# Eight-core decoder kernel: order of the fold matmuls inside two kinds of job, and one accumulation group per bank

**Trace summary.** The page is one execution under the profiler, slowest core; times in us unless marked ns, Lnnn a source line. Parts: engine busy times, 40 slices in busy tenths (PEclk is TensorE's granted clock), DMA queues, the critical chain, the costliest instruction groups (busy, mean ns, idle before and its releaser), DMA issues. The chain is left out here.

```text
span 762.9 us, 16561 instructions; the slowest of 8 cores (747.1 to 762.9 us)
## 1 busy us (share of the span) xinstructions
PE 670.9 (88%) x6804; PEld 511.8 (67%) x6804; DVE 436.5 (57%) x935; ACT 338.5 (44%) x779; POOL 186.4 (24%) x189
## 2 busy tenths in 40 slices
PE   2968988898898888899998679999999997878998
PEld 2747776677776777678796355565656696645675
DVE  1678776877968768644354476666566235452111
ACT  2845742347335542422322366666566313452221
POOL 1013004510343005521223033333323101331121
PEclk9999999999999989968879699999999998799999
DMA  6060020303011020814400720000000089001700
GB/s 208 17 214 2 22 93 1 114 2 114 1 48 67 3 85 1 259 35 130 114 1 1 302 71 1 1 1 1 1 1 1 1 286 397 4 1 48 263 0 8
DMA packets 11163, 55.71 MB, mean 73 GB/s; under 512 B 2576, under 2 KB 4240, under 8 KB 6864
## 3 DMA queue, kind: packets, MB, share of 16 engines
q1 hardware_dynamic: 10944, 54.39, 20.8%
q10 hardware_dynamic: 144, 0.26, 0.1%
HBM read 54.46 MB, written 0.13 MB: 72 GB/s over the span
## 5 line engine op out<-in xcount | busy, mean ns | idle before, releaser
L1169 DVE SCALAR_TENSOR_TENSOR dn_ct<-dn_raw,dn_cw,dn_ct 128x256 f32<-128x256 f32 x192 | 88.4, 526 | 1.9 <-ACT dn_ct L988 1.7
L1652 POOL TENSOR_SCALAR mla_prob<-mla_prob,mla_rec 128x1601 f32<-128x1601 f32 x32 | 51.4, 1605 | 120.5 <-DVE mla_rec L1724 120.5
L709 PE MATMUL bank<-xnT,dn_w 128*128 128x256 f32 x256 | 64.6, 405 | 7.4 <-DMA dn_w<-in_dn_w 4.5
L1700 DVE TENSOR_REDUCE mla_nh<-bank 128x1 f32<-128x800 f32 x64 | 60.5, 986 | 11.4 <-PE bank L1582 11.2
L709 PEld LDWEIGHTS bank<-xnT,dn_w 128*128 128x128 f32 x256 | 49.9, 202 | 16.2 <-DMA dn_w<-in_dn_w 4.7
L1582 PE MATMUL bank<-mla_rot,mla_q 64*128 64x400 f32 (+1 forms) x256 | 56.4, 548 | 2.4 <-DVE mla_q L1570 1.6
L1676 ACT ACTIVATE mla_prob<-bank,mla_nm 128x800 f32<-128x800 f32 x32 | 29.8, 930 | 56.7 <-DVE mla_nm L1703 56.7
L1616 PE MATMUL bank<-mla_PT,mla_kv 128*64 128x256 f32 (+1 forms) x416 | 51.1, 386 | 2.0 <-ACT mla_cT L1664 2.0
L1598 PE MATMUL bank<-ident,mla_prob 128*128 128x128 f32 x384 | 48.0, 273 | 2.2 <-DVE mla_PT L1713 2.2
L1133 POOL TENSOR_TENSOR dn_R<-dn_vp,dn_ks 128x512 f32<-128x512 f32 x8 | 10.0, 1267 | 152.6 <-DVE dn_ks L1270 152.6
L1616 PEld LDWEIGHTS bank<-mla_PT,mla_kv 128*64 128x64 f32 (+1 forms) x416 | 28.4, 136 | 27.4 <-issue 11.6
(11 more groups left out here) (278 smaller groups left out, 1403.1 us busy)
## 6 DMA issues: line engine op xcount, KB each, us to landing
moe_ring<-in_m_w SPq DMA_DIRECT2D x16, 1152.0 KB, 15.0
dn_w<-in_dn_w SPq DMA_DIRECT2D x4, 2048.0 KB, 10.2
dn_wz<-in_dn_wz SPq DMA_DIRECT2D x4, 1024.0 KB, 8.1
dn_wo<-in_dn_wo SPq DMA_DIRECT2D x4, 1024.0 KB, 7.8
fold_square<-in_mla_square SPq DMA_DIRECT2D x4, 768.0 KB, 5.2
fold_wide<-in_mla_wide SPq DMA_DIRECT2D x4, 640.0 KB, 4.2
fold_low<-in_mla_low SPq DMA_DIRECT2D x1, 1536.0 KB, 7.2
ffn_gate<-in_f_gate SPq DMA_DIRECT2D x1, 1024.0 KB, 6.1
```

The costliest lines, as they stand in the source:

```text
L709: last = nc.tensor.matmul(m.bank[:, bank, SEQ * a:SEQ * a + SEQ], w[:, k, 2 * hf + a, HW * ch:HW * ch + HW], m.xnT[:, k, :], start=(k == 0 ...
L1169: t.scalar_tensor_tensor(out=ct[s][:, ch, j], in0=raw[:, ch, j, i:i + SEQ], scalar=cw[s][:, j, ch, i:i + 1], in1=ct[s][:, ch, j], op0=ALU. ...
L1652: self.nc.gpsimd.tensor_scalar(self.prob[:, u % 2, :], self.prob[:, u % 2, :], self.rec[:, u % 2:u % 2 + 1], 1.0, ALU.mult, ALU.mult).then ...
L1700: nc.vector.tensor_reduce(self.nh[:, u % 2, half:half + 1], m.bank[:, 2 * half:2 * half + 2, 0:width], mybir.AxisListType.XY, ALU.max, neg ...
```

**Old kernel.**

| what | value |
|---|---|
| median of the runs | 766.98 us |
| the profiled execution, its own time | 764.65 us |
| its span on the slowest core (core 3) | 762.9 us |
| TensorE busy (PE) | 670.9 us, 88% |
| TensorE weight loads (PEld) | 511.8 us, 67% |
| VectorE, ScalarE, GpSimd busy | 436.5, 338.5, 186.4 us |
| `f1` and `f2` jobs | the first starts at 324.80 us, the last at about 399 us |
| PE's waits for other engines, 322 to 420 us | 4.1 us in 8 waits |

**Computes.**

```python
q_hk = (hidden_q @ Wq.T).reshape(b, s, H, K)             # H=16 heads, K=128
q_big = jnp.einsum('bshk,hkq->bshq', q_hk, w_kc_q)       # 192 wide
q_r = jnp.einsum('bshq,hqr->bhsr', q_big, W_qr)          # 64 wide
k_r = jnp.einsum('bld,hdr->bhlr', kv_rope, W_kr)
scores = jnp.einsum('bhsr,bhlr->bhsl', q_r, k_r)
attn = jax.nn.softmax(scores, axis=-1)
ctx_c = jnp.einsum('bhsl,bld->bhsd', attn, kv_rope)
ctx_lat = jnp.einsum('bhsd,hkd->bshk', ctx_c, w_kc_kv)
out = ctx_lat.reshape(b, s, H * K) @ Wo.T
```

**Patch.** In `f1`, the four matmuls with a 64x128 stationary tile now come first, then the four with a 64x64 one; before they alternated. In `f2`, the four with a 128x128 stationary tile come first, then the four with a 64x128 one. The bank of `f2` is one accumulation group: `start` is set on its first matmul and `stop` on its last, where before each head had its own pair. The number of matmuls, their operands and the jobs' places stay.

```diff
         if kind == "f1":
             pe.wait_ge(self.s_low, 16)
             for i, h, c in heads:
-                wqr, wkr = self.lowpart(i, h, 0, CQ), self.lowpart(i, h, CQ, L)
-                nc.tensor.matmul(m.bank[:, bank, L * c:L * c + L], wqr[:, 0:P], wkr, start=True, stop=True)
-                last = nc.tensor.matmul(m.bank[self.rows(i), bank, 4 * L + L * c:5 * L + L * c], wqr[:, P:CQ], wkr,
+                nc.tensor.matmul(m.bank[:, bank, L * c:L * c + L], self.lowpart(i, h, 0, CQ)[:, 0:P],
+                                 self.lowpart(i, h, CQ, L), start=True, stop=True)
+            for i, h, c in heads:
+                last = nc.tensor.matmul(m.bank[self.rows(i), bank, 4 * L + L * c:5 * L + L * c],
+                                        self.lowpart(i, h, 0, CQ)[:, P:CQ], self.lowpart(i, h, CQ, L),
                                         start=True, stop=True)
...
             for i, h, c in heads:
                 nc.tensor.matmul(m.bank[:, bank, L * c:L * c + L], self.squarepart(i, h, 0, KW), self.f1A[:, c, :],
-                                 start=True, stop=False)
+                                 start=(c == 0), stop=False)
+            for i, h, c in heads:
                 last = nc.tensor.matmul(m.bank[:, bank, L * c:L * c + L], self.lowpart(i, h, CQ + L, KW),
-                                        self.f1B[self.rows(i), c, :], start=False, stop=True)
+                                        self.f1B[self.rows(i), c, :], start=False, stop=(c == 3))
```

**After the run.** The edit saved 1.3% of the run time.

The kernel takes 756.38 us (median of five runs, lowest 754.67), against 766.98 us before. The ratio is 0.9866 with a 95% interval of 0.9835 to 0.9898: 10.3 us less, worked out from the ratio. The profiled execution took 754.79 us; its slowest core, core 0, spans 753.0 us. TensorE is busy for 658.4 us (87%) instead of 670.9. VectorE (436.6), ScalarE (338.1) and GpSimd (185.8) are as before. The instructions are 16,561 in both.

What follows compares the result with a forecast made beforehand. The prediction took TensorE to bound the last delta round. Eight fold jobs at 0.8 us make 6.4 us, nearly all reaching the end; 6 us off 766.98 gives 761.0 us, range 756.5 to 765.8.

Steps and rivals of the forecast that it cites:

- That TensorE bounds the stage: Last delta round, where the fold jobs stand: TensorE busy for all of 330 to 340 us, so shorter jobs shorten the stage.
- 0.12 us per change of shape, 0.8 us a job, 6.4 us in eight jobs: In f1 and f2: each change of tile shape costs 0.12 us; grouping removes six or seven per f2, 6.4 us in all.
- the next weight load is kept from hiding behind the running matmul: In f1 and f2: the claimed reason why a change of tile shape costs 0.12 us.
- The single accumulation group costs nothing: In f2: one accumulation group changes no count of instructions and should cost nothing.
- Where the clock is down, a little more: Fold jobs at a lowered clock (0.67 in one stretch) take longer and may give back a little more; no size given.
- the opposite one: Denser TensorE work lowers the clock: twenty microseconds more at 1.2 GHz add 10 us against 6.4 saved, 770.6 us.
- Little turns into waits: Behind the first fills and the last f2, TensorE comes later than its data, so nearly all the saving reaches the end.

**Why the prediction was right in direction and short in size.**

The kernel went from 766.98 to 756.38 us, 10.3 us less by the ratio, where 6 us less were forecast. The main cause is that TensorE no longer changes the shape of its stationary tile from one matmul to the next in eight fold jobs. At full clock an f1 job fell from 2.46 to 1.63 us and the last f2 job from 2.80 to 1.96 us; the other f2 jobs by 0.83 to 0.90 us; four of each make 6.7 us. They lie in a stage (from the first f1 to the first transpose of the output part) where TensorE was busy for 77.0 of 78.8 us. A second part, 6.2 us less of TensorE's time in the profiled executions, came through TensorE's clock, and 2.2 us were lost to waits.

**That TensorE bounds the stage: right.** The stage shrank from 78.8 to 68.1 us (medians of eight cores), with the other engines' work unchanged, and these 10.7 us are about the kernel's gain of 10.3 us.

**0.12 us per change of shape, 0.8 us a job, 6.4 us in eight jobs: right in the sum, measured 6.7 us.** The two factors were each a little off. The prediction took the pace of one shape from the f3 job, 0.24 us a matmul, which has a change of shape at its end in it; within a run of one shape the 128-column tiles follow each other after 0.22 us. So a change costs 0.14 us (0.36 less 0.22), and six go from each job, seven inner ones becoming one: 0.83 and 0.84 us. Three runs isolate it. With only f1 regrouped, f1 took 1.63 us and f2 kept 2.80 us. With only f2 regrouped it was the reverse, 2.46 and 1.96 us. With f1 still alternating, but with both matmuls on a 64x128 tile, f1 took 1.92 us although it loaded more weights (in the seven inner changes it saved 1.0 us, and four lower matmuls went from 0.12 to 0.22 us each), so neither the order of bank regions nor the operands is to blame. The Trainium skill (TensorEngine Tiling (Array Packing), Key Properties) says that switching the tiling mode, as opposed to the tile, drains TensorE. The trace agrees that such a switch costs: 0.14 us for these small f32 matmuls, when the rows change from 128 to 64 (f2) and when only the columns do (f1). The prediction said that the next weight load is kept from hiding behind the running matmul, and the load's records agree: within one shape it starts 0.06 us ahead of its matmul, at a change of shape together with it (316.66 us both, in the kernel before). Whether TensorE drains first and the load waits for that, no run tells.

**The single accumulation group costs nothing: right.** With the flags changed alone and the order left alternating, the last f2 stayed at 2.80 us. By the Trainium skill (PSUM — Partial Sum Buffer, The four PSUM rules) two open groups in one bank and quadrant cannot both carry the starting flag, so the flags are what the new order needs for its sums. No run here tried the order without them.

**Where the clock is down, a little more: the step that failed.** The prediction had it as "a little more", without a number in the sum, and it was 6.2 us. TensorE ran at 1.2 GHz for 25.2 us of the stage before and for 10.2 us after. Two things follow. The f1 and f2 jobs together fell by 8.6 us (22.9 to 14.3), 1.9 us more than at full clock. At the low clock an alternating f1 takes 4.0 us, four pairs of 1.01 us each (kernel before, core 7, timeline of TensorE):

```profile
335.60 0.68 PE L1435 MATMUL bank<-fold_low 64*128 64x64 f32 x2
336.21 0.47 PE L1436 MATMUL bank<-fold_low 64*64 64x64 f32 x2
336.61 0.68 PE L1435 MATMUL bank<-fold_low 64*128 64x64 f32 x2
```

A grouped one that ran there for all but its first 0.3 us took 2.69 us. And the work that the change does not touch, all other matmuls of the stage, took 4.3 us less (54.1 to 49.8 us busy). The cores of one kernel, which all do the same work, show this price by themselves: before, TensorE was busy for 74.7 us on a core with 20 us at 1.2 GHz and for 80.3 us on one with 34; after, for 60.0 us with none and 65.9 us with 14. That is 0.4 us for each microsecond at 1.2 GHz, and 15 us less make about 6. Over whole runs the mean core had 12 us less of it, so some 5 us (an estimate from these numbers) is the more usual size. The prediction held the clock to be what it was, and the only case that it priced was the opposite one, that denser work would lower it and the kernel take 770.6 us. The runs show the contrary: the grouped matmuls follow each other faster, and yet the clock stayed up for longer; one core ran the whole stage at 2.4 GHz, in 65.7 us.

**Little turns into waits: too mild.** The prediction took 0.4 us off for this (6.4 to 6 us). TensorE's idle time in the stage rose from 1.8 to 4.0 us (medians). On one core it now waits 0.9 us for VectorE at the first transposes (L762) and 0.9 us at the second f3. Seven cores have pauses of 0.2 to 2.0 us in which it waits for nothing that the profile shows, and two wait 0.3 and 0.7 us for the weights of an f4 (L1443), which none did before. The sum is 6.7 at full clock, plus 6.2 by the clock, less 2.2 in waits: 10.7 us.

**The range.** The measured median, 756.38 us, lies 4.6 us under the 761.0 us forecast and 0.1 us under the lower end of the range, 756.5; the ratio times the median before gives 756.7 us, just inside. That it reached so far was luck: no term of the sum led to its lower end.

**Why the clock stays up is open in part.** The rows show what TensorE did before the clock fell. Twice in the stage an f2 job and an f1 job stand back to back. In the kernel before, such a pair takes 5.2 to 6.6 us, and on all eight cores the clock fell to 1.2 GHz within each pair or at most 1 us behind it, 16 times out of 16, while TensorE was busy without a gap. This is the second pair on core 0, 346.5 to 352.3 us (windows view: stretch, length, busy time and instructions of PE, PEld, DVE, ACT and POOL, then the granted clock, DMA share, GB/s):

```profile
346.50:350.20 3.70, 3.70 (x28) 2.99 (x24) 0.81 (x2) 0.38 (x1) 0.00 (x0) 1.00 0.98 245
350.20:357.00 6.80, 6.80 (x154) 6.01 (x152) 2.73 (x5) 2.67 (x6) 3.76 (x2) 0.50 0.24 79
```

With both jobs grouped a pair takes 3.2 to 3.6 us, and such a fall came 2 times out of 16. With only f2's flags changed it came 16 times, with only f1 regrouped 9, with f1 alternating on one shape of tile 11, and with only f2 regrouped once. These are single executions, but they point to the order within f2, more than to that within f1, as what kept the clock up. With the grouped order and repeated matmuls in place of the saved time, the fall came 13 times out of 16, the median core had 22.6 us at the low clock, and the kernel took 766.0 us again; so the alternation itself is not needed for it, though pauses of 1.8 to 6.4 us a core blur that run. Nor does the low clock shrink in proportion to the work taken out. With only f1 regrouped, only f2 regrouped, or f1 alternating on one shape, 2 to 3.5 us of TensorE's work are gone, and the median core had 13, 7 and 10 us at 1.2 GHz in the stage, against 25 before. What in a pair brings the clock down, no run isolates.

**What to carry to other kernels.**

In a stretch where TensorE is busy and the matmuls are small, sort independent matmuls so that those with one shape of stationary tile stand together, and look for a gap from start to start that is longer than the same tile shows in a uniform run. If the order cannot be changed, padding the smaller tile to the shape of the larger one can still pay: 1.92 against 2.46 us here. When such a stretch also shows a low granted clock, look at what TensorE did before each fall, and forecast both: the time taken out, and how much of the stretch will still be at the low clock, with a range wide enough for it. Here each microsecond at 1.2 GHz cost 0.4 us.

**What the runs showed of the hardware.**

- A change of the stationary tile's shape costs 0.14 us at full clock (0.84 us for six of them in an f2) for f32 matmuls with 64 moving columns that otherwise take 0.12 us (64x64 tile) to 0.22 us (128 columns) each. At the low clock an alternating f1 takes 1.6 times its full-clock time, not twice (4.0 against 2.46 us); a grouped one that ran there for all but 0.3 us took 2.69 us against 1.63.
- Where TensorE was busy for 98% of a stage (77.0 of 78.8 us), the granted clock was at 1.2 GHz for a third of it. At 94% (64.1 of 68.1 us) it was for a seventh. These are two measurements and no rule. The clock also fell while TensorE was busy without a gap (3.70 of 3.70 us before the fall at 350.20 us). The cores of one run differ: 0 to 14 us in the kernel after, 20 to 34 us in the kernel before.
- There are pauses in which TensorE waits for nothing that the profile shows: none in the stage of the kernel before, up to 1.5 us at a time in the kernel after, and up to 3.7 us (3.5 us on core 1) in the one with 36 repeated matmuls (1,237 records in place of 1,166). What brings them is not shown.
